# One mask method for both query tiles of a fused cross-attention and FFN kernel, its copies moved ahead of the later weights, and new instruction orders

## What was changed

Both tiles now use the stacked mask: `q_m` and `k_m` hold both tiles, and the identity matmul and `mask_k` are gone. ScalarE writes the maximum rows of both tiles straight into `q_m` (two ACTIVATEs of one partition each), after the copy of q has landed; the row DMAs are gone. The copies of tile 0 (`units mput kput qput*4`) stand ahead of Wo and every slab in SyncE's list, those of tile 1 behind two slabs and `rows`. The first q spread uses a zero-padded selector, `sel_wide`, and writes to another bank. The two ScalarE halves of Wo move in among the exponentials. ScalarE makes `mask_s` in place of GpSimd. All five lists change.

```diff
@@ -55,29 +56,30 @@
 
 
 SP_ORDER = order("""
-    x wk c*2 wq cols sel masks wq wv wo slab*2 units kput mput*2 rows qput*2 slab*2 put slab put slab put slab
-    put slab*5 y*4
+    x wk c*2 wq cols sel masks wq wv units mput kput qput*4 wo slab*2 rows units kput mput qput*2 slab*10 y*4
 """)
 PE_ORDER = order("""
-    warm*18 xT warm*8 xT warm*2 k q*2 spk q*2 warm spq warm*4 spq mxh*2 q*2 mxh*2 q mxh q spq mxh*2 mrow v mxh
-    spq mxh v mxh mrow mxh sc mxh sc mxh*2 mrow sc mxh sc mxh wt*2 mxg mrow wt*2 sc mxg sc denT mxg wt sc mrow
-    mxg sc wt mxg wt*2 mrow mxg sc denT sc mxg wt mrow wt attT mxg sc*2 attT sc out mrow out wt*2 sc*2 wt sc x2T
-    wt*3 denT gu attT gu denT out attT gu out gu*2 down x2T gu*7 down*5
+    warm*21 xT warm*5 xT warm*2 k warm*2 q*2 spk q spq q mxh*2 warmm*4 q mxh spq q mxh q mxh*2 q spq mxh mrow mxh
+    warmm mxh spq v mxh*2 mrow sc mxh sc mxh v mxh*2 mrow sc*2 mxh wt*2 mxg sc mrow wt*2 mxg sc*2 mxg sc denT wt
+    mxg wt*2 attT mxg wt mxg denT mxg mrow mxg sc attT sc out mrow out sc wt sc mrow wt*3 x2T sc denT sc gu wt*2
+    mrow gu sc*2 attT gu wt*2 out denT gu attT gu out gu down x2T down gu*6 down*4
 """)
 ACT_ORDER = order("""
-    ld_ident warm wk ch xh ch wq xh wq gates kh pad_m mask_k qh spk wq qh wq spq_lo wv spq wo qh wo qh spq nm spq
-    nm exp*2 nm exp*2 nm un exp*3 nm exp un nm exp*2 nm ath exp ath exp*2 nm un exp*3 h2h un th ath th fh ath fh
-    th fh th*2 fh*2 h2h th*2 fh th fh th fh th fh th fh th fh*2
+    ld_ident warm wk ch xh ch xh wq*2 gates kh mask_s pad_m qh spk wq spq_lo qh wq wv spq qh*2 spq nm spq nm
+    exp*2 nm exp*2 wo nm exp*2 un exp wo exp ath un nm exp ath exp nm exp*2 nm un h2h exp*2 th nm fh th exp*2 ath
+    th fh un fh th ath fh th*2 fh*2 h2h th*2 fh*2 th*2 fh th fh th fh*2
 """)
 DVE_ORDER = order("""
-    stats1*2 ln1 wk cl ln1 xl cl wq columns xl wq gates kl mask_m spk ql*2 spq_hi mx*4 ql mx ql mx*4 v mx*11 atT
-    mx*8 atT mx*2 atl mx*2 atl x2 stats2 ln2 h2l atT ga atl ff atT ga ff fl atl fl ga ff x2 fl stats2 ga ff ln2
-    ga fl ff fl h2l ga ff ga fl ff ga fl ff ga fl ff ga fl ff ga fl ff ga fl ff fl y*4
+    stats1*2 ln1 wk ln1 cl*2 xl columns xl wq kl wq ql spk spq_hi mask_m mx ql mx*3 ql mx*3 ql mx*6 v mx*3 gates
+    mx*6 atT mx*4 atl mx*2 atT mx*4 atl x2 stats2 ln2 h2l atT ga ff fl ga ff atl ga ff fl*2 atT ga atl ff fl x2
+    ga stats2 ff ga ln2 ff fl*2 h2l y*2 ga ff ga ff fl*2 ga ff ga ff fl ga ff fl ga ff fl*2 y*2
 """)
 POOL_ORDER = order("""
-    power1*2 mask_q wql*2 wvl wo cast wo cast xb cast*5 power2 cast*5 power2 ya*2
+    power1*2 sel_wide mask_q wql*2 wvl wo cast xb wo cast*6 power2 cast*5 power2 ya*2
 """)
 CAST_BY = {"Pool": tuple(range(12)), "DVE": (), "ACT": ()}
+
+Q_PUTS = [(0, (m,)) for m in range(CHUNKS)] + [(1, (0, 1)), (1, (2, 3))]
...
-                    sp.dma_start(q_m[high_rows, :, :, :, :].rearrange("p m b i q -> p (m b i) q"),
-                                 units_in).then_inc(units_put, 16)
+                    sp.dma_start(q_m[high_rows, n, :, :, :].rearrange("p b i q -> p (b i) q"),
+                                 units_in).then_inc(units_put[n], 16)
                 if name == "kput":
-                    sp.wait_ge(spread_done, 2)
-                    sp.dma_start(k_m[low_rows, :, :, :].rearrange("p b g l -> p b (g l)"),
+                    sp.wait_ge(ks_done, 2)
+                    sp.dma_start(k_m[low_rows, 2 * n:2 * n + 2, :, :].rearrange("p b g l -> p b (g l)"),
                                  ks[low_rows, :, :].rearrange("p (o g) l -> p o (g l)", o=1).broadcast_to(
-                                     [64, 2, G * L])).then_inc(k_put, 16)
+                                     [64, 2, G * L])).then_inc(k_put[n], 16)
                 if name == "qput":
-                    sp.wait_ge(spread_done, 2 * (CHUNKS + 1))
-                    sp.dma_start(q_m[low_rows, :, n, :, :].rearrange("p m i q -> p m (i q)"),
-                                 qs[64 * n:64 * n + 64, 1, :, :].rearrange("p (m i) q -> p m (i q)", m=CHUNKS)).then_inc(
-                                     q_put, 16)
+                    t, chunks = Q_PUTS[n]
+                    sp.wait_ge(q0_done, 1)
+                    sp.wait_ge(spread_done, chunks[-1] + 1)
+                    pairs = slice(4 * chunks[0], 4 * chunks[-1] + 4)
+                    for b in range(2):
+                        sp.dma_start(q_m[low_rows, t, b, pairs, :],
+                                     qs[64 * b:64 * b + 64, t, pairs, :]).then_inc(q_put[n], 16)
                 if name == "mput":
                     sp.wait_ge(mask_m_ready, 1)
-                    sp.dma_start(k_m[high_rows, n, :, :],
-                                 mask_m[high_rows, n, :].rearrange("p (o l) -> p o l", o=1).broadcast_to(
-                                     [64, G, L])).then_inc(mask_put, 16)
-                if name == "put":
-                    sp.wait_ge(nm_done, CHUNKS + n + 1)
-                    if n == 0:
-                        sp.wait_ge(q_put, 32)
-                    for b in range(2):
-                        sp.dma_start(q_m[MAX_ROW:MAX_ROW + 1, n, b, :, :], nm[4 * b:4 * b + 4, n, :]).then_inc(rows_put[n], 16)
+                    for s in (2 * n, 2 * n + 1):
+                        sp.dma_start(k_m[high_rows, s, :, :],
+                                     mask_m[high_rows, s, :].rearrange("p (o l) -> p o l", o=1).broadcast_to(
+                                         [64, G, L])).then_inc(mask_put[n], 16)
...
+                if name == "sel_wide":
+
+                    pool.memset(sel_wide[:, :, :, :], 0.0).then_inc(sel_zero, 1)
+                    pool.wait_ge(sel_zero, 1)
+                    pool.wait_ge(ld_sel, 16)
+                    for r in range(4):
+                        strip = slice(32 * r, 32 * r + 32)
+                        last = pool.tensor_copy(sel_wide[strip, r, :, :], sel[strip, 2, :, :])
+                    last.then_inc(sel_wide_ready, 1)
+                    pool.wait_ge(sel_wide_ready, 1)
...
-                    act.activation(spread_q(0, 2), from_spread(0, 2), ACT.Copy).then_inc(spread_done, 1)
+                    act.activation(spread_q(0, 2), mxb[:, 0, :].rearrange("p (i t q) -> p i t q", i=2, t=TT), ACT.Copy).then_inc(spread_done, 1)
                 if name == "spq":
                     m = n + 1
                     act.wait_ge(spread_ready, m + 2)
-                    act.activation(spread_q(4 * m, 4), from_spread(0, 4), ACT.Copy).then_inc(spread_done, 2)
-                if name == "mask_k":
...
                     act.activation(tg[:, :], cols[:, C_G:C_G + 2], ACT.Tanh).then_inc(tanh_g, 1)
                 if name == "nm":
                     t, m = divmod(n, CHUNKS)
                     act.wait_ge(mrow_ready, n + 1)
-                    if t == 0:
-                        for b in range(2):
-                            row = 64 * b + MAX_ROW
-                            last = act.activation(qs[row:row + 1, 0, 4 * m:4 * m + 4, :].rearrange("p i q -> p (i q)"), tpb[row:row + 1, :],
-                                                  ACT.Copy)
-                        last.then_inc(nm_done, 1)
-                    else:
-                        act.activation(nm[:, m, :], tpb[0:8, 0:P], ACT.Copy).then_inc(nm_done, 1)
+                    act.wait_ge(q_put[q_put_of(t, m)], 32)
+                    for b in range(2):
+                        row = 64 * b + MAX_ROW
+                        last = act.activation(q_m[MAX_ROW:MAX_ROW + 1, t, b, 4 * m:4 * m + 4, :].rearrange("p i q -> p (i q)"),
+                                              tpb[row:row + 1, :], ACT.Copy)
+                    last.then_inc(nm_done, 1)
...
                 if name == "spq":
                     pe.wait_ge(q_low, n + 1)
-                    pe.wait_ge(spread_done, 2 * (n + 1))
+                    if n == 0:
+
+                        pe.wait_ge(sel_wide_ready, 1)
+                    elif n == 1:
+                        pe.wait_ge(ks_done, 2)
+                    else:
+                        pe.wait_ge(spread_done, n)
+                    for r in range(4):
+                        for part, half in enumerate((qh, ql)):
+                            if n == 0:
+                                last = mm(mxb[:, r // 2, L * (r % 2):L * (r % 2 + 1)], sel_wide[:, r, part, :], half[:, n, :],
+                                          start=part == 0, stop=part == 1)
                     for part, half in enumerate((qh, ql)):
                         for r in range(4):
                             strip = slice(32 * r, 32 * r + 32)
-                            last = mm(quad[:, r, 0:L], sel[strip, 2, part, :], half[strip, n, :],
-                                      start=part == 0, stop=part == 1)
+                            if n > 0:
+                                last = mm(quad[:, r, 0:L], sel[strip, 2, part, :], half[strip, n, :],
+                                          start=part == 0, stop=part == 1)
```

(128 more changed lines are left out.)

17 lines of the change are left out of this document (6 added, 11 removed).

## The computation

```python
xn = layernorm(x)
q, k, v = xn @ Wq.T + bq, ctx @ Wk.T + bk, ctx @ Wv.T + bv
scores = einsum("bgrqd,bgkd->bgrqk", q, k) / sqrt(16)
scores = where(mask | pad, -inf, scores)
out = einsum("bgrqk,bgkd->bgrqd", softmax(scores), v) @ Wo.T + bo
x = x + tanh(g_xattn) * out
h = layernorm(x)
ffn = ((silu(h @ fp8(gate_w) * gate_scale) * (h @ fp8(up_w) * up_scale)) @ fp8(down_w)) * down_scale
x = x + tanh(g_ffn) * ffn
```

## Baseline

| | before |
|---|---|
| median of 2 runs | 103.86 us (103.39 to 104.33) |
| the profiled execution | 104.06 us |
| its span on the slowest core (core 7) | 102.0 us |
| spans of the 8 cores | 98.4 to 102.0 us |
| busy: TensorE matmul / VectorE / ScalarE / GpSimd | 91.7 / 66.5 / 54.6 / 41.4 us |
| moved by the DMA queue of the loads, copies and stores | 16.74 MB |
| SBUF copies to k_m and q_m (with the units from HBM) | 2 MB, 512 KB each of k, mask, units and q |

### One profiled run, no edit

How to read it: one execution, slowest core, us unless ns; L and a number is a source line. 1 busy time by engine, 2 the same in 40 slices (tenths; PEclk the granted TensorE clock), 3 DMA queues, 4 the chain that set the end, 5 groups by cost and what they waited for, 6 DMA issues and landing times.

```text
span 102.0 us, 2869 instructions; the slowest of 8 cores (98.4 to 102.0 us)
## 1 busy us (share of the span) xinstructions
PE 91.7 (90%) x1153; PEld 62.3 (61%) x1153; DVE 66.5 (65%) x236; ACT 54.6 (54%) x103; POOL 41.4 (41%) x44
## 2 busy tenths in 40 slices
PE   4993999999999979999869998699999999999970
PEld 1332676456544635556535587677976999985850
DVE  0049999599988649879732622469996566868331
ACT  5006879996789875748581883044253246362000
POOL 4005076999997099700553405528620000000500
PEclk9999999999999999999999999999999999999999
DMA  0899999999999993036892299995000000000211
GB/s 14 256 258 281 304 335 343 295 304 207 216 200 210 210 340 158 6 73 243 289 242 87 56 357 262 260 381 241 2 6 0 0 6 0 0 6 0 95 59 51
DMA packets 6076, 16.98 MB, mean 166 GB/s; under 512 B 624, under 2 KB 3184, under 8 KB 5872
## 3 DMA queue, kind: packets, MB, share of 16 engines
q1 hardware_dynamic: 5920, 16.74, 56.8%
q10 hardware_dynamic: 144, 0.07, 0.3%
HBM read 14.70 MB, written 0.52 MB: 149 GB/s over the span
## 4 chain that ended last, share of the span: by engine, by line
PE 71%; DVE 9%; DMA 9%; ACT 4%; issue 4%; SPq 1%
PE mxb L865 12%; PE quad L881 10%; PE quad L865 7%; PE avb L813 6%; DMA xin<-in_x 6%; PE quad L779 4%; PE mxb L732 4%; DMA q_m<-nm 3%; PE tpb L693 3%; PE mxb L838 3%; PE quad L786 3%; PE quad L796 2%; PE mxb L740 2%; PE mxb L664 2%; ACT ws L467 2%
## 5 line engine op out<-in xcount | busy, mean ns | idle before, releaser
L571 DVE CUSTOM_DVE_ANT_0 junk<-mxb,mask_q 128x256 bf16<-128x256 f32 x64 | 23.4, 420 | 5.4 <-PE mxb L740 3.3
L467 ACT ACTIVATE ws<-quad 128x1024 f32<-128x1024 f32 x16 | 16.1, 1024 | 3.9 <-PE quad L786 2.1
L664 PE MATMUL mxb<-warm_pe 128*128 128x512 bf16 x33 | 10.3, 462 | 1.3 <-POOL warm_pe L331 1.3
L881 PE MATMUL quad<-wd,f_hl 128*128 128x256 fp8e4 (+1 forms) x72 | 10.7, 308 | 0.0
L491 ACT ACTIVATE th<-mxb,tanh_s 128x128 f32<-128x128 f32 x16 | 5.0, 364 | 10.0 <-PE mxb L865 10.0
L813 PE MATMUL avb<-ws,va 128*32 128x128 f32 x256 | 9.5, 277 | 0.7 <-issue 0.5
L865 PE MATMUL mxb<-h_l,wg 128*128 128x128 f16 x64 | 8.0, 219 | 1.4 <-issue 1.4
L391 POOL TENSOR_TENSOR xin<-xin,xb 128x256 f32<-128x256 f32 x2 | 1.4, 724 | 18.6 <-DVE xin L642 18.6
L881 PEld LDWEIGHTS quad<-wd,f_hl 128*128 128x128 f16 x72 | 7.0, 98 | 3.1
L813 PEld LDWEIGHTS avb<-ws,va 128*32 128x32 f32 x256 | 6.5, 109 | 2.9 <-issue 2.2
L865 PE MATMUL mxb<-h_h,wg 128*128 128x128 f16 x64 | 8.1, 219 | 0.0
(11 more groups left out here) (151 smaller groups left out, 219.9 us busy)
## 6 DMA issues: line engine op xcount, KB each, us to landing
st_f<-in_gate_w SPq DMA_DIRECT2D x3, 768.0 KB, 10.8
st_f<-in_up_w SPq DMA_DIRECT2D x3, 768.0 KB, 11.7
st_f<-in_down_w SPq DMA_DIRECT2D x2, 768.0 KB, 10.3
st_wq<-in_Wq_t SPq DMA_DIRECT2D x2, 512.0 KB, 9.3
st_wo<-in_Wo_t SPq DMA_DIRECT2D x1, 1024.0 KB, 12.0
st_wq<-in_gate_w SPq DMA_DIRECT2D x1, 768.0 KB, 4.4
st_wo<-in_up_w SPq DMA_DIRECT2D x1, 768.0 KB, 5.3
st_wq<-in_down_w SPq DMA_DIRECT2D x1, 768.0 KB, 13.1
```

The source lines that it names most:

```text
L467: act.activation(ws[:, n % WS, :, :, :].rearrange("p b j q -> p b (j q)"), quad[:, score_banks(n), :], ACT.Exp, scale=1.0 / SSC).then_inc( ...
L571: last = dve.tensor_tensor_reduce(junk[:, n % 2, i, :], mxb[:, b, L * i:L * (i + 1)], mask_q[:, t, :], -1.0 / SM, 3.4e38, ALU.add, ALU.min ...
L664: mm(mxb[:, 0, :], warm_pe[:, 0:P], warm_pe[:, :], start=True, stop=True)
L881: last = mm(bank, d[:, c, tile(t)], wd8[:, c, part], start=c == 0 and s == 0, stop=c == FT - 1 and s == 1)
```

## Expected

Bound by TensorE's fixed list and its last arrivals (row DMA, weight slabs behind GpSimd's casts). About 5 us of slip, partly filled, against 3 us of gain: about 2.5 us more, 106.5 us, range 101.5 to 110.5.

## On the chip

The kernel now needs 15.9% more time.

The changed kernel takes 121.49 us (median of 11 runs, 119.71 to 123.16) against 104.6 us (median of 10) for the kernel before on the same chip: ratio 1.159, 95% interval 1.152 to 1.166. It is slower by about 16%. The medians in this document are of all executions; the ratios and their intervals leave out those in a slower state, so differences are taken from the ratios where the two disagree.

A forecast was written before the change was run, and what follows sets the result against it.

The forecast's parts named there:

- the root: Second layernorm's root stays behind the seventh slab's cast in GpSimd's list, so the transposes of x2 slip by about 5 us.
- The seventh slab: Weight slab in the DMA queue: with 14.4 MB to move up to it, it lands near 60 us instead of 55.2.
- the time in which the queue stands still: DMA queue idle from about 13 us until mask and q exist, near 20 us; counted as 6 us.
- The copies themselves: 2.1 MB of added copies; about 2 MB run at 207 GB/s with DMA engines full, against 321 GB/s for weights.
- the other way that the prediction gave: Copies, clear of the weights, move at 321 GB/s; the seventh slab is there by 53 us, the time is 101.5 us.
- A group of tile 0's scores: On TensorE: 0.61 us instead of 0.54 + 0.33 us; eight groups save 2.1 us.
- the row DMA: The 2.89 us row DMA in the chain of waits goes away.
- The rows by ScalarE: ScalarE's maximum rows, some 0.6 us, stand in the chain in place of the row DMA.
- The gain of 3 us: Saved score groups and row DMA, less about 1 us for tile 1's maximum rows and the wider first spread.
- credit for filling the gap: Work moved forward fills part of the about 5 us by which the transposes of x2 slip; no separate size given.

## Afterwards

### Why the prediction was wrong

The forecast was slower, 106.5 us with a range up to 110.5; the kernel took 121.49 us. The direction held, the size did not, and most of the loss came by a path that the prediction did not have.

**The main cause.** The stacked form needs 2 MB of copies for tile 0, 1.5 MB of them only once mask, k and q exist (about 20 us) and before tile 0's scores, on the same DMA queue that has to bring in the weights. With the instruction lists of the four compute engines as before the change, and Wo and two slabs ahead of the copies in the queue, the kernel took 105.66 us with these copies left out (zeros in their place) and 117.81 us with them in: 12.2 us, or 0.118 of the ratio to the kernel before, against a total loss of 0.159 (16.9 us). With the new lists the copies cost about 9 us (119.15 against 110.10; ratios 1.151 and 1.059, from two chips). The rest, along the ratios to the kernel before: 1.013 for the stacked scores, the rows by ScalarE and the selector without copies and new lists; to 1.131 with the copies; to 1.151 with the new lists; to 1.159 with Wo and two slabs put behind the copies. The last two steps are not shown one by one, as the intervals of their ratios overlap.

**The step that failed.** The prediction took both tiles' scores to start on time and priced the copies' waits at nothing: it saw the loss only at the root, the reciprocal root of the second layernorm, behind GpSimd's cast of the seventh weight slab. In the trace tile 0's first score came 2.9 us late (28.50 to 31.39 us), as ScalarE's first maximum row had to wait for the copy of q, and tile 1's came 13.9 us late (45.53 to 59.41). On the way there ScalarE waited for Wo (1.76 us, until 39.7), and at the end for tile 1's own copies (about 4 us), which stood behind Wo, two slabs and the constants. About 5 of the 13.9 us do not need tile 0's copies: without them, and with the new lists, tile 1's first score still started at 50.83 us. With the root moved ahead of the sixth and seventh casts, and nothing else changed, the kernel took 117.57 us (ratio 1.131 for 1.159): the cast that the prediction named is worth about 3 us.

**The seventh slab.** In the prediction the longer queue brings the seventh slab near 60 us, and the transposes of x2 later by 5 us. The slab landed at 69.86 us and the transposes slipped by 13.9 us (58.66 to 72.54). That the slab and the root would be late was right; the term that was mis-sized is the time in which the queue stands still. It was taken as 6 us, up to about 20 us, with a full queue behind it. By the DMA shares of the trace (0.69 from 10 to 28 us, 0.33 from 28 to 36 us) the engines stood idle for about 11 us between 10 and 36 us (an estimate). From 28 to 36 us the queue moved only 71 GB/s, as ScalarE's list has the last q spread behind a maximum row that waits for the first q copy, the last q copies wait for that spread, and Wo stands behind them, issued at 32.5 us. The copies themselves were priced by their bytes, and rightly (207 GB/s assumed, 204 measured from 46 to 56 us), so the other way that the prediction gave, copies at 321 GB/s and 101.5 us, did not come.

**In three orders of the queue one side was always late.** With the weights behind the copies the first maximum row started at 29.1 us and the seventh cast at 69.9; with Wo and two slabs ahead of the copies the row started at 34.1 and the cast at 68.0; with tile 1's copies moved forward the row started at 29.2 and the cast at 69.2. The three took 121.5, 119.2 and 120.5 us.

**The gains.** A group of tile 0's scores did take 0.60 us, as said, where TensorE ran at full clock, and the row DMA is gone. The rows by ScalarE were under-priced: 0.59 us is one ACTIVATE, and a row takes two, 1.19 us. The gain of 3 us that the prediction set against the loss shows in no run: without tile 0's copies and with the old lists the changed form is still at 1.013 of the kernel before (1.003 to 1.023). In that run TensorE stood 0.93 and 0.74 us (core 7) for rows of ScalarE among tile 1's scores; whether that is what uses up the gain was not run.

**The lists.** The prediction gave the new orders credit for filling the gap. Without the copies they cost 4.4 us (110.10 against 105.66). The chain of waits of the run with the new lists and without the copies goes from Wo's first half on ScalarE (36.75 us, before the change 20.64 us) over the staging buffer to the seventh slab, issued at 50.07 us; which of the four lists carries how much of the 4.4 us was not run.

**The clock.** In the changed kernel TensorE's granted clock was 1.00 until TensorE stood from 40.0 to 43.2 us, and 0.50 right after (43.2 to 46 us), 1.2 of 2.4 GHz. It was back at 1.00 from 48 to 53 us. While TensorE was busy for only 2.6 of the 4 us from 50 to 54 us, it fell again, and it stayed at 0.50 through the wait from 55.3 to 59.4 us and until 63.6 us. Behind a third hole (69.0 to 72.5 us) the first 32 matmuls of the gate and up products took 2.95 us, where 32 of the same took 1.79 us later. The Trainium skill ("TensorE: Matmul & The Clock Gate", What's actually happening) says that the half rate is the default and that activity releases it; the trace agrees, with 0.50 behind each hole and 1.00 again after a busy stretch (63.6 to 69 us). What the clock adds to the loss was not measured by itself; it follows from the waits.

### What to carry to other kernels

A copy inside SBUF that sits between a result and its first use cost this queue twice: the copy had to wait for what was queued (the first maximum row at 34.1 us with the weights ahead), and what was queued behind it had to wait for it (Wo issued at 32.5 us with the weights behind). Before replacing arithmetic by a layout that DMAs must build, follow the chain (source ready, issue, landing, first reader, and what the reader's in-order list holds back), and compare it with the matmul time to be saved, here 2.1 us (an estimate, 0.26 us for each of eight groups) against 12. Changes of order within the queue moved the lateness here; taking copies out removed most of it, though only with zeros in their place, which is a measurement and not a kernel to use.

### What the hardware showed that was not expected

In the run with the old lists and all copies, a 64 KB copy took 1.9 us at the least and 10.00 us when weights and larger copies were queued ahead of it. The Trainium skill ("DMA: Bandwidth & Descriptors", Queues, rings and completion order) says that each DMA engine consumes the descriptors of a ring in order; the trace agrees: all of these were issued from SyncE on one queue, and when the late one was issued (23.9 us) about 1.3 MB of what had been issued before it had not been moved yet (an estimate from the bytes issued, 7.4 MB, and 257 GB/s up to then).

Issuing was not free either. In the changed kernel SyncE took 0.6 us to issue a q copy in the median and 7.09 us for one of tile 1's, and the third slab behind them went out only at 49.08 us. What held that issue up is not shown.

While tile 1's copies ran (46 to 56 us), the engines were full at a share of 1.07 and moved 204 GB/s, against 358 GB/s, mostly for weights, right after (56 to 62 us). The same page of the Trainium skill (Where 436 GB/s comes from) lets the fabric bind copies from SBUF to SBUF, at 435 GB/s for all 16 ports. The measurement is less than half of that. The stretch holds constants and units from HBM too, and the copies read and write 64 of the 128 partitions each; no run here shows which of the two, if either, sets the rate.
